# Attention weights written by VectorE to the partitions of their key state, without TensorE transposes, and four places for outgoing heads

**Profile.** One profiled execution on the slowest core, in us unless ns is written; L12 is line 12 of the kernel. 1 busy time (PEld: TensorE's weight loads), 2 busy tenths in 40 slices (PEclk: granted clock), 3 DMA queues, 4 the chain that ended last, 5 costly groups with the idle time before them and its releaser, 6 DMA issues. The chain is left out here.

```text
span 3145.1 us, 35218 instructions
## 1 busy us (share of the span) xinstructions
PE 2939.6 (93%) x13136; PEld 2420.6 (77%) x13136; DVE 1263.7 (40%) x1114; ACT 948.7 (30%) x1311; POOL 904.3 (29%) x633
## 2 busy tenths in 40 slices
PE   8999999999999999999699999999979899796397
PEld 6888887888888888888488888888858687575375
DVE  4323355624322020000343333333355268788525
ACT  2000011100222020000355556555523145555423
POOL 5555545755545545444500000000022000000000
PEclk9999999999999999999899999999989999898698
DMA  5222224422544343221410111110089654544101
GB/s 181 74 69 74 74 100 171 146 70 74 180 158 149 121 154 103 68 74 60 149 50 18 39 53 53 53 53 27 23 266 316 262 193 169 195 170 160 54 20 34
DMA packets 145268, 350.61 MB, mean 111 GB/s; under 512 B 14641, under 2 KB 51505, under 8 KB 131506
## 3 DMA queue, kind: packets, MB, share of 16 engines
q1 hardware_dynamic: 122882, 255.48, 25.3%
q10 hardware_dynamic: 19008, 85.99, 6.8%
q0 software_dynamic: 3328, 8.46, 0.8%
HBM read 242.92 MB, written 108.01 MB: 112 GB/s over the span
## 5 line engine op out<-in xcount | busy, mean ns | idle before, releaser
L220 PE MATMUL ps<-mov_hi,w_hi 128*128 128x512 f32 x2176 | 675.2, 392 | 18.9 <-DVE mov_lo L354 13.0
L220 PE MATMUL ps<-mov_lo,w_hi 128*128 128x512 f32 x2176 | 672.4, 390 | 0.0
L220 PE MATMUL ps<-mov_hi,w_lo 128*128 128x512 f32 x2176 | 672.1, 390 | 0.0
L196 POOL TENSOR_TENSOR w_hi<-w_stage,zeros 128x512 fp32r<-128x512 f32 x272 | 381.8, 1404 | 668.2 <-PE ps L220 505.4
L220 PEld LDWEIGHTS ps<-mov_hi,w_hi 128*128 128x128 f32 x2176 | 408.9, 188 | 109.0 <-issue 12.7
L220 PEld LDWEIGHTS ps<-mov_lo,w_hi 128*128 128x128 f32 x2176 | 409.9, 188 | 85.6
L220 PEld LDWEIGHTS ps<-mov_hi,w_lo 128*128 128x128 f32 x2176 | 409.8, 188 | 85.6
L199 POOL TENSOR_TENSOR w_lo<-w_stage,w_hi 128x512 fp32r<-128x512 f32 x272 | 424.8, 1562 | 21.3
L270 ACT ACTIVATE out_sb<-ps,bias_cols 128x1024 f32<-128x1024 f32 x68 | 76.0, 1117 | 1084.8 <-PE ps L220 1084.7
L1262 PE MATMUL ri_banks<-int_hi,a_parts 128*128 128x512 f32 x1024 | 331.4, 403 | 36.7 <-DMA a_parts<-attn_scratch 22.4
L887 POOL DMA_DIRECT2D int_stage<-in_int_w x16 | 10.6, 662 | 945.6 <-DVE o_lo L1002 731.6
(11 more groups left out here) (229 smaller groups left out, 4186.7 us busy)
## 6 DMA issues: line engine op xcount, KB each, us to landing
w_stage<-in_w_enc SPq DMA_DIRECT2D x272, 256.0 KB, 2.9
a_parts<-attn_scratch SPq DMA_DIRECT2D x64, 1024.0 KB, 5.7
u_scratch<-out_sb ACTq DMA_DIRECT2D x68, 512.0 KB, 2.6
attn_scratch<-attn_sb ACTq DMA_DIRECT2D x32, 1024.0 KB, 6.9
load_sb<-u_scratch SPq DMA_DIRECT2D x32, 512.0 KB, 5.2
h_scratch<-load_sb ACTq DMA_DIRECT2D x32, 512.0 KB, 5.0
load_sb<-h_scratch SPq DMA_DIRECT2D x32, 512.0 KB, 4.7
o_scratch<-o_sb SPq DMA_DIRECT2D x64, 256.0 KB, 2.0
```

What stands on the lines that cost most here:

```text
L196: pool.tensor_tensor(w[0][:, q, :], w_stage[:, q, :], zeros[:], ALU.add) \
L220: last = pe.matmul(ps[:, j, half * HALF:(half + 1) * HALF], w[wp][:, q, kk * P:(kk + 1) * P], mov[mp][:, k, half * HALF:(half + 1) * HALF] ...
```

**Starting point.**

- median of 3 runs: 3148.18 us (3145.9 to 3148.21)
- the profiled execution's own time: 3147.0 us
- its span in the trace: 3145.1 us
- PE busy: 2939.6 us, 93%
- PE weight loads: 2420.6 us, 77%
- DVE busy: 1263.7 us, 40%
- ACT busy: 948.7 us, 30%
- POOL busy: 904.3 us, 29%

**Computes.**

```python
ar = einsum('bhnd,bhmd->bhnm', qr, kr) + einsum('bhnd,bhmd->bhnm', qi, ki)
ai = einsum('bhnd,bhmd->bhnm', qi, kr) - einsum('bhnd,bhmd->bhnm', qr, ki)
mag = jnp.sqrt(ar ** 2 + ai ** 2 + 1e-08) * HD ** (-0.5)
w = jax.nn.softmax(mag, axis=-1)                       # 4 x 4 per row and head
out_r = einsum('bhnm,bhmd->bhnd', w, vr)...
out_i = einsum('bhnm,bhmd->bhnd', w, vi)...
attn_r = out_r @ Wo_r.T + bo_r                         # the next stage
```

**Modification.** The softmax's last multiplication, which was one instruction that kept the weights on the partitions of the query state, becomes 16 small ones, each of 32 partitions by 32 columns, that write to the partitions of the key state. VectorE's spread of these gives at once the block that `weigh` needs, so `turn`, `read_turned` and the identity go. VectorE's spread waits for `weigh` of two heads before instead of for `turn`. The heads that go out have four places in SBUF instead of two. The scores and the outputs no longer share PSUM banks.

```diff
+        SPREADS = 2
...
-        spread = sb("spread", [P, 2, GROUPS, N, GR])
-        spread_t = sb("spread_t", [P, 2, GROUPS, P])
-        o_sb = sb("o_sb", [P, 2, N, P])
+        by_key = sb("by_key", [P, HEADS * GROUPS, N])
+        spread_t = sb("spread_t", [P, SPREADS, GROUPS, N, GR])
+        OUTS = 4
+        o_sb = sb("o_sb", [P, OUTS, N, P])
...
-        ps_pt = [ps_x[:, 2, :], ps_x[:, 0, :]]
-        ps_o = [ps_x[:, 3, :], ps_x[:, 1, :]]
+        ps_o = [ps_x[:, 2, :], ps_x[:, 3, :]]
...
-                    sp.dma_start(scr["o"][tile, h], o_sb[:, h % 2, :, :].rearrange("p n b -> p (n b)")) \
-                        .then_inc(o_stored[h % 2], 16)
+                    sp.dma_start(scr["o"][tile, h], o_sb[:, h % OUTS, :, :].rearrange("p n b -> p (n b)")) \
+                        .then_inc(o_stored[h % OUTS], 16)
...
-            def turn(tile, h):
-                pe.wait_ge(spread_done, HEADS * tile + h + 1)
-                pe.wait_ge(turned_out, HEADS * tile + h + 1)
-                for g in range(GROUPS):
-                    last = pe.transpose(ps_pt[h % 2][:, g * P:(g + 1) * P],
-                                        spread[:, h % 2, g, :, :].rearrange("p m b -> p (m b)"),
-                                        ident[:])
-                last.then_inc(turned, 1)
...
-                pe.wait_ge(turned_out, 2 + HEADS * tile + h + 1)
+                pe.wait_ge(spread_done, 1 + HEADS * tile + h + 1)
                 pe.wait_ge(o_out, HEADS * tile + h + 1)
                 for g in range(GROUPS):
                     last = pe.matmul(ps_o[h % 2][:, g * P:(g + 1) * P],
                                      v_sb[:, g, h, :, :].rearrange("p c d -> p (c d)"),
-                                     spread_t[:, h % 2, g, :], start=True, stop=True)
+                                     spread_t[:, h % SPREADS, g, :, :].rearrange("p n b -> p (n b)"),
+                                     start=True, stop=True)
...
-            def read_turned(tile, h):
-                act.wait_ge(turned, 2 + HEADS * tile + h + 1)
-                act.activation(spread_t[:, h % 2, :, :].rearrange("p g q -> p (g q)"), ps_pt[h % 2],
-                               ACT.Copy).then_inc(turned_out, 1)
...
-                dve.tensor_tensor(mag[:], mag[:], total[:].unsqueeze(2).broadcast_to([P, HG, N]),
-                                  ALU.mult).then_inc(weights_done, 1)
+                dve.wait_ge(spread_done, 1 + HEADS * tile)
+                for n in range(N):
+                    queries = slice(n * GR, (n + 1) * GR)
+                    for m in range(N):
+                        last = dve.tensor_tensor(by_key[m * GR:(m + 1) * GR, :, n], mag[queries, :, m],
+                                                 total[queries, :], ALU.mult)
+                last.then_inc(weights_done, 1)
...
-                dve.wait_ge(turned, HEADS * tile + h + 1)
+                dve.wait_ge(o_done, HEADS * tile + h + 1)
                 dve.tensor_tensor(
-                    spread[:, h % 2, :, :, :].rearrange("p g m b -> p (g m) b"),
-                    mag[:, h * GROUPS:(h + 1) * GROUPS, :].rearrange("p g m -> p (g m)")
+                    spread_t[:, h % SPREADS, :, :, :].rearrange("p g n b -> p (g n) b"),
+                    by_key[:, h * GROUPS:(h + 1) * GROUPS, :].rearrange("p g n -> p (g n)")
```

More of the change, by code:

```diff
@@ L484, in attention_phase @@
         total = sb("total", [P, HEADS * GROUPS])
-        spread = sb("spread", [P, 2, GROUPS, N, GR])
-        spread_t = sb("spread_t", [P, 2, GROUPS, P])
-        o_sb = sb("o_sb", [P, 2, N, P])
+        by_key = sb("by_key", [P, HEADS * GROUPS, N])
+        spread_t = sb("spread_t", [P, SPREADS, GROUPS, N, GR])
+        OUTS = 4
+        o_sb = sb("o_sb", [P, OUTS, N, P])
         same_row = sb("same_row", [P, GR])
-        ident = sb("ident", [P, P])
         qk_bias = sb("qk_bias", [P, 5, DK])
@@ L522, in attention_phase @@
         spread_done = sem("spread_done")
-        turned = sem("turned")
-        turned_out = sem("turned_out")
         o_done = sem("o_done")
         o_out = sem("o_out")
-        o_stored = [sem(f"o_stored{j}") for j in range(2)]
+        o_stored = [sem(f"o_stored{j}") for j in range(OUTS)]
         block = ctx.enter_context(nc.Block())
@@ L554, in load_s @@
                         .then_inc(s_loaded[c], 16)
-            for j in range(2):
+            for j in range(OUTS):
                 sp.sem_inc(o_stored[j], 16)
@@ L578, in _ @@
             store_o(ROW_TILES - 1)
-            for j in range(2):
-                sp.wait_ge(o_stored[j], 16 * (HEADS // 2 * ROW_TILES + 1))
+            for j in range(OUTS):
+                sp.wait_ge(o_stored[j], 16 * (HEADS // OUTS * ROW_TILES + 1))
         @block.gpsimd
@@ L584, in _ @@
             pool.memset(mag_eps[:], MAG_EPS).then_inc(consts_set, 1)
-            pool.memset(ident[:], 0.0).then_inc(consts_set, 1)
             pool.memset(same_row[:], 0.0).then_inc(consts_set, 1)
-            pool.wait_ge(consts_set, 3)
-            pool.affine_select(out=ident[:], in_=ident[:], compare_op=ALU.not_equal, fill=1.0,
-                               base=0, pattern=[[-1, P]], channel_multiplier=1).then_inc(consts_set, 1)
             for n in range(N):
-                pool.wait_ge(consts_set, 4 + n)
+                pool.wait_ge(consts_set, 2 + n)
                 pool.affine_select(out=same_row[:], in_=same_row[:], compare_op=ALU.not_equal,
@@ L603, in _ @@
             pool.wait_ge(gathered, 16 * N * ROW_TILES)
-        CONSTS = 4 + N
+        CONSTS = 2 + N
         @block.tensor
@@ L634, in score @@
                 pe.wait_ge(scores_masked, HEADS * tile + h + 1)
-                if h == 0:
-                    pe.wait_ge(turned_out, 2 + HEADS * tile)
-                    pe.wait_ge(o_out, 2 + HEADS * tile)
                 for g in range(GROUPS):
@@ L667, in _ @@
             pe.sem_inc(bank_full, FILLS)
-            pe.sem_inc(turned, 2)
-            pe.wait_ge(consts_set, CONSTS)
+            pe.sem_inc(o_done, SPREADS)
             with pe.Fori(0, ROW_TILES) as tile:
@@ L685, in _ @@
                             score(tile, 2 * (DK - 1) + g)
-                turn(tile, 0)
                 for h in range(HEADS):
-                    if h + 1 < HEADS:
-                        turn(tile, h + 1)
                     weigh(tile, h)
@@ L694, in _ @@
             act.sem_inc(bank_read, BANKS)
-            act.sem_inc(turned_out, 2)
             act.sem_inc(o_out, 2)
@@ L734, in read_v @@
                     .then_inc(bank_read, 1)
-            def read_turned(tile, h):
-                act.wait_ge(turned, 2 + HEADS * tile + h + 1)
-                act.activation(spread_t[:, h % 2, :, :].rearrange("p g q -> p (g q)"), ps_pt[h % 2],
-                               ACT.Copy).then_inc(turned_out, 1)
             def read_o(tile, h):
-                act.wait_ge(o_done, HEADS * tile + h + 1)
-                act.wait_ge(o_stored[h % 2], 16 * (HEADS // 2 * tile + h // 2 + 1))
-                act.activation(o_sb[:, h % 2, :, :].rearrange("p n (g b) -> p g n b", b=GR),
+                act.wait_ge(o_done, SPREADS + HEADS * tile + h + 1)
+                act.wait_ge(o_stored[h % OUTS], 16 * (HEADS // OUTS * tile + h // OUTS + 1))
+                act.activation(o_sb[:, h % OUTS, :, :].rearrange("p n (g b) -> p g n b", b=GR),
                                ps_o[h % 2].rearrange("p (g n b) -> p g n b", n=N, b=GR), ACT.Identity,
@@ L761, in _ @@
                     read_v(tile, 1, g)
-                read_turned(tile, 0)
                 for h in range(HEADS):
-                    if h + 1 < HEADS:
-                        read_turned(tile, h + 1)
                     read_o(tile, h)
@@ L770, in _ @@
             dve.sem_inc(scores_masked, 1)
+            dve.sem_inc(spread_done, 1)
             dve.wait_ge(consts_set, CONSTS)
```

**Effect.** New time over old: 1.0016, so close to no change.

| | before | after |
|---|---|---|
| median | 3147.35 us (20 runs) | 3151.64 us (20 runs) |
| ratio after to before | | 1.0016, 95% interval 1.0010 to 1.0023 |
| span of the profiled execution | 3145.1 us | 3149.8 us |
| PE busy in it | 2939.6 us | 2926.3 us |
| ACT busy in it | 948.7 us | 917.5 us |

A forecast was written before the change was run, and what follows sets the result against it. TensorE was taken as busy nearly all the time in attention, with the gain in each row tile's tail. Seven tiles' 2.8 us plus the eighth's 3.7 us gave 6.5 us, so 3141.7 us, between 3137.5 and 3146.5 in 8 of 10.

The forecast's parts named there:

- The pace of the weighings without transposes: Tail of each attention row tile: weighing 1.06, hand-over, read-out 0.69, hand-over over two PSUM places, about 1.95 us for two heads.
- VectorE would not follow: Tile boundary: weighings issued 3.2 us sooner, but VectorE's low parts still end at 1730.80; projections start 0.4 us earlier, seven times.
- The last tile: Eighth row tile, without a next tile: last read-out near 1728.4 instead of 1732.12, so the next stage moves up 3.7 us.
- The 16 small multiplications: VectorE's softmax end: at 0.35 us each they'd end near 1720, first spread perhaps 0.4 us late; likely shorter and hidden.
- their bound of 0.35 us: Time taken for each small VectorE multiplication, that of a reciprocal of 32 columns; they were called likely shorter.
- The rival, stores limited by their rate at 1.33 us a head: Tile tails: VectorE's last spread 1.5 us later, PE loses 1.1 us in seven tiles, about 3155 us; slower had 0.10.
- the sum: Whole attention stage: 0.4 us in each of seven tiles, 2.8 us, and 3.7 us from the eighth: 6.5 us won.
- the 2.8 us wait: TensorE at a tile boundary, in the forecast's times: weighings issued by about 1728.1, next projections near 1730.9.

**Why the prediction was wrong.**

The forecast was 6.5 us faster, 3141.7 us; measured was 3151.64, 5 us slower by the ratio.

The main cause of the outcome: with the transposes gone, TensorE finishes the eight weighings of a tile earlier but has to wait 2.53 us for VectorE, which still splits the next tile's states behind its last spread. Behind six of these seven waits the granted clock was at 0.50 for about 3 us, and each such drop cost about 1.5 us (1.3 to 1.6, by the tiles with one less the tile without). Filling the wait with useless matmuls, with nothing else changed, kept the clock full and took the kernel from a ratio of 1.0016 to 0.9985 of the kernel before (0.9976 to 0.9995). With the wait removed, by VectorE's split of the next tile's real states moved forward, no drop followed either.

The Trainium skill, on the page TensorE: Matmul & The Clock Gate, section "What's actually happening", says that a gate in front of the array passes all or half of the clock's pulses by how busy the engine was recently. The windows here agree: 1.00 ahead of the wait and 0.50 behind it.

Point by point:

- The pace of the weighings without transposes was forecast as 1.95 us for two heads and measured as 2.06 (8.22 us for eight). Right in its mechanism: two places in PSUM, each held for weighing and read-out.
- That VectorE would not follow, and the projections would start only 0.4 us earlier in each of seven tiles, was right: 0.32 us, with the last low parts of the next tile as what ended the wait.
- The last tile was to bring 3.7 us and brought 3.2. Right.
- The 16 small multiplications were to be hidden. They took 3.52 us, 0.22 a piece, and ended at 1715.77; with the first two spreads behind them, VectorE was done at 1717.10, 1.0 us before the first weighing began. Right; their bound of 0.35 us was too high. The Trainium skill, on the page VectorE: DVE Perf Modes, section "The TRN2 errata — SBUF-src ops pay a fixed extra latency per instruction", says that every VectorE instruction that reads SBUF pays a fixed part, so that many small tiles pay it many times. The trace agrees: one instruction of 128 columns took 0.29 us before, and 16 of 32 columns, four times as many columns in all, take twelve times that.
- The rival, stores limited by their rate at 1.33 us a head, didn't happen. With four places no read-out waited for a store, and with two places put back the weighings took 1.25 us a head and ScalarE waited 36.4 us for stores in the attention stage. The 0.72 us wait of the kernel before was thus one for a place. What the rival had foreseen came with the two places: VectorE's last spread ended 1.0 us later than in the kernel before (forecast 1.5), a tile took 0.62 us longer (91.87 against 91.25; forecast 1.1), and the kernel was slower (ratio 1.0013, 1.0003 to 1.0022) without a single drop of the clock in its trace.
- The step that failed is the sum: 7 times 0.4 us and 3.7 us, 6.5 us in all. It takes the time that TensorE stands still as free, as if the projections behind it ran as fast as in the kernel before. It had the 2.8 us wait in its own numbers (weighings issued by 1728.1, projections from 1730.9) and gave it no price. Six drops cost 9.0 us: from the first projection of the second tile to the output projection's first read-out the changed kernel took 672.3 us, and with the wait filled 663.2. That is more than all that was won. The prediction did not think of a drop of the clock; it is the missing term.

The sum as measured, for the attention stage and its hand-over: 7 x 0.32 = 2.2 us and 3.2 us won, 9.0 us lost, so 3.6 us lost. The traces show 3.2 (776.4 against 773.2), since the first tile, before any drop, was 0.3 us shorter in the changed kernel. That lies within the 3.1 to 7.2 us by which the whole kernel is slower, at its lower end. The rest isn't settled. Outside of attention the work is the same, but the two profiled executions differ there too: up to attention's first projection 1535.3 us before and 1532.3 after, and from the output projection's first read-out to the end 836.6 before and 841.1 after. Of the six kernels traced, the two with transposes took longest in the first of these parts (1535.3 and 1536.9, the others 1532.3 to 1534.3) and shortest in the last (836.6 and 835.9, the others 838.3 to 841.1). With one trace of each, chance and an effect of the change can't be told apart there.

That the change itself was sound is shown by the order of VectorE's work. With the next tile's real states split where VectorE had waited for the exponential, the changed kernel took 3122.38 us, a ratio of 0.9932; the same move without the change gave 1.000. Before, the time of the transposes covered VectorE's split, and it could be won only once that had moved.

**What to carry to other kernels.**

When work is taken from TensorE, look at once for what it waits on next, and price the wait twice: its length, and what the projections or products behind it lose if the granted clock falls. Here 2.53 us of standing still cost about 1.5 us more in six cases of seven, and 1.69 us cost nothing more. First move the other engines' work for the next tile into stretches in which they idle (VectorE waited 2.0 us for an exponential and 4.5 us for a square root in each tile), then shorten TensorE's part; either step alone brought nothing here, and both together 0.7%.

**What the runs showed of the hardware that was not expected.**

- A wait of 2.53 us behind a stretch in which TensorE was busy for 8.07 of 8.20 us (in the tile shown; the others are alike) was followed by a granted clock of 0.50 at five of seven boundaries from the first matmul on, at one 0.6 us later, and at one not at all; waits of 1.69 us were followed by none in seven. These stood behind less dense weighings (8.13 us busy of 10.01), and no run changed the length of the wait alone. The same kernel, at the same point of each tile, thus had tiles of 90.94 and of 92.55 us.
- The drop lasted about 3 us and then the clock was full again, with the starts of the matmuls behind the wait 0.43 us apart in place of 0.23.
- Sixteen VectorE multiplications of 32 partitions by 32 columns, which read one quarter of the partitions and write the same or another, took 0.20 to 0.22 us each (all 128 in the trace), whichever quarters were joined.
